# A quantised feed-forward on one core: padded inner chunks, a new order of stages, merged block scales

## The chip, the core and the metric

The kernel runs on one core of one Trainium2 chip. The metric is device time in microseconds (us) from launch to end, the median of several executions. The engines are named as the profile names them: PE (TensorE, matrix products; PEld is its weight load), DVE (VectorE), ACT (ScalarE), POOL (GpSimd), SP (SyncE, which issues the transfers here).

## The reference

Two layers, each attention and then feed-forward, on x of shape [4, 2048, 256] in float32. Only the last block, the quantised feed-forward of layer 1, is touched:

```python
# BLOCK = 16, H = 256, I = 704
def fp4_quant_dequant(x):                 # per block of 16 along the last dim
    scale = max(max|x_block| / 6, 1e-12)
    xn = x / scale
    q = GRID[searchsorted(MID, |xn|)] * sign(xn) * scale
def fp4_linear(x, w): return fp4_quant_dequant(x) @ fp4_quant_dequant(w).T
gate = fp4_linear(h, w_gate);  y = fp4_linear(h, w_up)     # 256 -> 704 each
out  = x + gb * fp4_linear(silu(gate) * y, w_down)         # 704 -> 256
# h = layernorm(x) * (1 + cb) + sb
```

## The kernel before

x stays in SBUF as 64 tiles of 128 rows by 256 (T = 64, TB = 16 tiles per batch, B = 4). `feedforward1` first quantises and turns the weights (w_gu: gate and up side by side, 1408 columns; w_down: 704 inner rows in 6 chunks of 128, the last one 64 rows), then sends the 64 tiles through a software pipeline. Each engine has a program of its own, in the order written; engines meet only at semaphores. A `Tiles` semaphore counts tiles: `ready(eng, g)` waits until tile g is done, `before(eng, g, n)` until tile g-n is done, so that a buffer is free. On DVE an `Order` object puts a wait behind each instruction that it is called on, so the next one starts after its end.

The work on tile g, in the order of its dependencies:

- ACT `x_normal` (normalise) and POOL `x_modulate` (multiply, then add: `h`);
- DVE `x_scale`: block maxima of h, scale, reciprocal, a factor, then xn = h * inv; ACT `x_absolute` (xa); DVE `x_round`: two roundings into xt, then xq = xt * scale;
- PE `turn_x` (2 transposes into PSUM), ACT `x_turn` (xT to SBUF), PE `gate_up` in thirds of 512, 512 and 384 columns;
- ACT `gate` (silu), DVE `h_scale`: act_h = up * silu, maxima, scale, reciprocal, factor, hn; ACT `h_absolute` (ha); DVE `h_round` (two roundings into ht); POOL `h_rescale` (hq);
- PE `turn_h` (6 transposes), ACT `h_turn` (three copies into hT), PE `down` (6 products over chunks), DVE `residual`, SP stores the tile.

`stream` lays these out with lags: in step s a stage with lag n treats tile s-n. It writes the first batch out and puts the other three into a loop of three turns, 16 tiles each. The order in a step is that of the list given to `stream`; for ACT it is

```python
stream(Order(act, None), TB, [(0, x_normal), (2, x_turn), (4, h_turn), (1, x_absolute), (3, h_absolute), (2, gate)])
```

and for DVE x_round (lag 2), h_round (4), residual (5), x_scale (1), h_scale (3). POOL also makes `w_gated` (w_down times the gate of the batch) once per batch. Every matmul in float32 is two PE instructions with a weight load each.

Of the kernel before, what the change touches and what calls it, by code (L numbers as in the profile page):

```python
# [15 lines left out]
ALU = mybir.AluOpType  # L16
# [3 lines left out]
P = 128  # L20
# [1427 lines left out]
def feedforward1(core, out):  # L1448

    nc, d = core.nc, core.dram  # L1450
    with ExitStack() as ctx:
# [10 lines left out]
        hq = sb("hq", [P, 2, FI])  # L1462
        xT = sb("xT", [P, 2, C, P])
        hT = sb("hT", [P, 2, FC, P])
        amax, scale, inv = sb("amax", [P, FI // QB]), sb("scale", [P, 2, FI // QB]), sb("inv", [P, FI // QB])
        xq, xn, xa, xt = sb("xq", [P, 2, D]), sb("xn", [P, 2, D]), sb("xa", [P, 2, D]), sb("xt", [P, D])
        xamax, xscale, xinv = sb("xamax", [P, D // QB]), sb("xscale", [P, 2, D // QB]), sb("xinv", [P, D // QB])
# [8 lines left out]
        hT_begun, modulated_x = sem("hT_begun"), sem("modulated_x")  # L1476
# [8 lines left out]
        LAST = FI - (FC - 1) * P  # L1485

# [7 lines left out]
        @block.sync  # L1494
        def _(sp):
            for i, (name, r, m, n) in enumerate(W):
                if i >= 2:
                    sp.wait_ge(w_normed, i - 1)
                if i >= 1:
                    sp.wait_ge(loaded, 16 * i)  # L1500
                sp.dma_start(w_raw[0:m, i % 2, 0:n], d[name][r:r + m, :]).then_inc(loaded, 16)
            held = Held(sp, core.sem("f1_queue_turns"))
            with sp.Fori(0, B) as b:
                with sp.Fori(0, TB) as t:
                    x_ready.ready(sp, b * TB + t)
                    held()
                    sp.dma_start(out[b, bass.ds(t * P, P), :], core.x[:, b * TB + t, :]).then_inc(stored, 16)
            sp.wait_ge(stored, 16 * T)

        @block.scalar  # L1510
        def _(act):
# [49 lines left out]

            def h_absolute(b, t):
                g = b * TB + t
                h_normed.ready(act, g)
                h_rounded.before(act, g, 2)
                h_abs.done(act.activation(ha[:, t % 2, :], hn[:, t % 2, :], ACT.Abs, scale=MAGIC))  # L1566

            def h_turn(b, t):
                g = b * TB + t
                h_turned.ready(act, g)  # L1570
                out_summed.before(act, g, 2)
                act.activation(hT[:, t % 2, 0:4, :], ps[:, 6, :].rearrange("p (c n) -> p c n", c=4), ACT.Copy  # L1572
                               ).then_inc(hT_begun, 1)
                act.activation(hT[:, t % 2, 4, :], ps[:, 7, 0:P], ACT.Copy).then_inc(hT_begun, 1)
                hT_ready.done(act.activation(hT[0:LAST, t % 2, 5, :], ps[0:LAST, 7, P:2 * P], ACT.Copy))  # L1575

            stream(Order(act, None), TB, [(0, x_normal), (2, x_turn), (4, h_turn), (1, x_absolute), (3, h_absolute), (2, gate)])

        @block.vector
        def _(dve):  # L1580
            order = Order(dve, o_sem)
            for s in (x_normed, x_quant, h_normed, h_rounded, x_ready):
                s.start(dve)

# [210 lines left out]
```

## Time and profile before

| | |
|---|---|
| time, median of 3 runs | 4521.84 us (4520.92 to 4523.11) |
| the profiled execution | 4526.76 us, span of its instructions 4524.9 us |
| mean granted TensorE clock | 0.946 of full speed |
| PE busy over the span | 4094.1 us (90%) |
| DVE busy | 3719.4 us (82%) |
| ACT busy | 2948.2 us (65%) |
| POOL busy | 541.0 us (12%) |
| DMA | 205.65 MB, mean 45 GB/s |

The shares are means over all stages; `feedforward1` is the last of them. Its tiles begin at about 3898 us of the span. How much of an engine's idle time counts is read from the waits inside this stage.

### The profile page before, as it was taken

The page shows a single profiled execution, that of the slowest core. Times are in us where ns is not written, and L with a number is a line of the kernel's source. Part 1 is how long each engine was busy: PE and PEld are TensorE (multiplying, and loading weights), DVE is VectorE, ACT ScalarE, POOL GpSimd, SP SyncE. Part 2 cuts the span into 40 slices and gives each one's busy share as a digit, 9 for nine tenths or more (in the row PEclk, how much of TensorE's full clock was granted, in tenths as well). Part 3 has the DMA queues.
Part 4 walks back from the last instruction along what each step waited for, and adds up shares of the span by engine and source line. Part 5 has one row for each costly group of instructions (what it writes and reads, how often), then busy time and mean ns, then how long its engine had stood idle before and what let it go on. Part 6 is the DMA issues. An engine that isn't in the chain of part 4 may idle for free. (4 is left out here: it accounts for less than half of the span.)

```text
span 4524.9 us, 62919 instructions
## 1 busy us (share of the span) xinstructions
PE 4094.1 (90%) x21308; PEld 1452.5 (32%) x21308; DVE 3719.4 (82%) x4679; ACT 2948.2 (65%) x5625; POOL 541.0 (12%) x624
## 2 busy tenths in 40 slices
PE   7776568879999999999999999999999997599998
PEld 4544224512222222222223222223222222255555
DVE  7676784588888888888887888887888882899998
ACT  3443555637888876888886888886888885333333
POOL 1222333300000000000000000000000000133332
PEclk9888668979999999999999999999999999799999
DMA  3000003511111211111111121111121210000000
GB/s 113 1 0 0 0 0 133 181 44 51 55 50 54 55 52 43 54 53 53 54 50 43 53 54 53 54 53 46 49 55 50 53 48 15 23 15 15 14 14 16
DMA packets 260697, 205.65 MB, mean 45 GB/s; under 512 B 169403, under 2 KB 221377, under 8 KB 259396
## 3 DMA queue, kind: packets, MB, share of 16 engines
q1 hardware_dynamic: 260420, 202.16, 15.4%
q8 instruction: 149, 2.44, 0.2%
q14 instruction: 128, 1.05, 0.1%
HBM read 142.32 MB, written 59.24 MB: 45 GB/s over the span
## 5 line engine op out<-in xcount | busy, mean ns | idle before, releaser
L1241 DVE TENSOR_REDUCE a_halves<-ps 128x1 f32<-128x1024 f32 x2048 | 2414.3, 1217 | 309.0 <-PE ps L1351 305.0
L1328 ACT ACTIVATE a_prob<-ps 128x512 f32<-128x512 f32 x4096 | 2215.2, 599 | 557.6 <-PE ps L1375 557.6
L1375 PE MATMUL ps<-a_qs,a_ks 98*128 98x512 bf16 x4096 | 1262.9, 385 | 16.1 <-ACT a_prob L1328 5.9
L1393 PE MATMUL ps<-a_prob,a_vh 128*32 128x512 f32 x8192 | 1092.7, 605 | 0.7 <-ACT a_prob L1328 0.7
L1375 PEld LDWEIGHTS ps<-a_qs,a_ks 98*128 98x128 bf16 x4096 | 323.9, 97 | 1301.7 <-ACT a_prob L1328 938.0
L1351 PE MATMUL ps<-a_km,a_qm 48*128 48x512 bf16 x4096 | 666.3, 389 | 78.2 <-DVE a_halves L1241 51.6
L1708 PE MATMUL ps<-f_w_gu,f_xT 128*128 128x512 f32 (+1 forms) x768 | 334.3, 572 | 32.4 <-ACT f_xT L1553 32.4
L1351 PEld LDWEIGHTS ps<-a_km,a_qm 48*128 48x128 bf16 x4096 | 183.6, 93 | 456.1 <-issue 217.4
L1290 POOL CAST a_top_hi<-a_top 128x16 bf16<-128x16 f32 x64 | 12.7, 198 | 2509.6 <-DVE a_top L1244 2509.6
L1393 PEld LDWEIGHTS ps<-a_prob,a_vh 128*32 128x32 f32 x8192 | 161.2, 108 | 418.1 <-issue 415.6
L1572 ACT ACTIVATE f_hT<-ps 128x512 f32<-128x512 f32 x64 | 38.2, 597 | 287.4 <-PE ps L1719 287.4
L1730 PE MATMUL ps<-f_w_gated,f_hT 128*128 (+3 forms) x768 | 193.3, 394 | 2.0 <-ACT f_hT L1575 2.0
L1708 PEld LDWEIGHTS ps<-f_w_gu,f_xT 128*128 128x128 f32 x768 | 137.4, 192 | 160.3 <-issue 95.6
L1730 PEld LDWEIGHTS ps<-f_w_gated,f_hT 128*128 128x128 f32 (+1 forms) x768 | 136.5, 190 | 62.5 <-issue 24.9
L1665 POOL TENSOR_TENSOR f_hq<-f_ht,f_scale 128x704 f32<-128x704 f32 x64 | 88.7, 1387 | 394.6 <-DVE f_ht L1436 389.8
L782 DVE SCALAR_TENSOR_TENSOR f_gT<-f_relu,f_w,f_gT 128x512 f32<-128x512 f32 x112 | 109.8, 980 | 11.7
L1039 PE MATMUL ps<-p_hT,p_w_qk 128*128 128x512 f32 x256 | 114.4, 600 | 0.0
L941 DVE TENSOR_TENSOR p_rest<-ps,p_parts 128x512 f32<-128x512 f32 x64 | 42.6, 683 | 86.0 <-ACT p_parts L998 86.0
L733 PE MATMUL ps<-a_mix,a_qT 128*128 128x136 f32 x256 | 69.7, 373 | 45.1 <-DVE a_qT L548 36.9
L871 PE MATMUL ps<-f_w_gated,f_gT 128*128 (+1 forms) x128 | 62.9, 585 | 49.0 <-DVE x L789 45.2
L201 DVE BATCH_NORM_STATS2 bns<-x 128x6 f32<-128x256 f32 (+1 forms) x256 | 93.5, 413 | 9.3 <-DMA x<-in_L_attn_x 6.4
L1566 ACT ACTIVATE f_ha<-f_hn 128x704 f32<-128x704 f32 x64 | 50.6, 790 | 60.3 <-DVE f_hn L1629 60.3
(199 smaller groups left out, 3532.3 us busy)
## 6 DMA issues: line engine op xcount, KB each, us to landing
qk_parts<-p_parts SPq DMA_DIRECT2D x64, 384.0 KB, 2.9
a_qm<-qk_parts SPq DMA_DIRECT2D x128, 128.0 KB
a_km<-qk_parts SPq DMA_DIRECT2D x128, 128.0 KB
o_rows<-a_o_raw SPq DMA_DIRECT2D x64, 256.0 KB, 11.5
a_qs<-qk_parts SPq DMA_DIRECT2D x64, 192.0 KB
a_ks<-qk_parts SPq DMA_DIRECT2D x64, 192.0 KB
x<-in_L_attn_x SPq DMA_DIRECT2D x4, 2048.0 KB, 14.8
v_rows<-p_v SPq DMA_DIRECT2D x16, 512.0 KB, 3.8
```

The source lines that it names most:

```text
L201: order.eng.bn_stats(core.bns[:, g, :], core.x[:, g, :]).then_inc(order.sem, 1)
L733: pe.matmul(out_ps[j % 2][:, c, :], qT[:, p, c, j * P:(j + 1) * P], mix[:, c, :], start=True, stop=True)
L782: relu_used.done(dve.scalar_tensor_tensor(gT[:, q % 2, :], relu[:, j, :], w2[:, j:j + 1], gT[:, q % 2, :], ALU.mult, ALU.add))
L1039: ins = pe.matmul(ps[:, 2 + i, :], w_qk[:, c, i * P:(i + 1) * P], hT[:, q % 2, c, :], start=(c == 0), stop=(c == C - 1))
L1241: step_read.done(dve.tensor_reduce(halves[:, n % 2, index // 2, index % 2:index % 2 + 1], wide, AX_X, ALU.max))
L1328: units_out.done(act.activation(prob[:, g % 2, q, :], ps[:, u % S_BANKS, :], ACT.Exp, scale=0.25))
L1351: ins = pe.matmul(slot[:, q, :], qm[a:a + MROWS, n % RING, t * P:(t + 1) * P], km[a:a + MROWS, n % RING, key:key + GN], start=True, stop=True)
L1375: units_in.done(pe.matmul(ps[:, u % S_BANKS, :], ks[0:ROWS + 2, n % RING, t * P:(t + 1) * P], qs[0:ROWS + 2, n % RING, q * GN:(q + 1) * GN ...
L1393: ins = pe.matmul(ps[32 * q:32 * q + 32, 3, :], vh[:, n % 2, t, :], prob[:, t % 2, q, :], start=(t == 0), stop=(t == TB - 1))
L1665: h_quant.done(pool.tensor_tensor(blocks(hq[:, p, :]), blocks(ht[:, p, :]), by_block(scale[:, p, :]), ALU.mult))
L1708: ins = pe.matmul(gu_ps[p][:, a:e], xT[:, p, c, :], w_gu[:, c, a:e], start=(c == 0), stop=(c == C - 1))
L1730: ins = pe.matmul(ps[:, 7, D:2 * D], hT[0:k, p, c, :], w_gated[0:k, b, c, :], start=(c == 0), stop=(c == FC - 1))
```

## The change

All of it lies in `feedforward1`.

- `stream` is gone from this block: the 71 steps (T + 7) are written out, without a loop.
- The lags change. Before: x_round and turn_x 2, h_scale 3, h_round, turn_h and down 4, residual 5. After: x_round 2, turn_x and gate_up and gate 3, hidden 4 (the first part of h_scale), h_round 5, turn_h 6, down and residual 7.
- DVE: the small scale instructions of x and h become one set on 60 columns (16 + 44). The product xq = xt * scale moves to POOL (`x_rescale`).
- hq has 768 columns, the last 64 zero, and the last 64 rows of w_gated's last chunk are zero: all six chunks are 128 rows.
- turn_h is split into 4 transposes and, after two thirds of gate and up, 2 more; both go through one PSUM bank. ACT copies them with two instructions, not three. `down` comes ahead of them, for the tile before.

```diff
-        hq = sb("hq", [P, 2, FI])
+        hq = sb("hq", [P, 2, FC * P])
+        X_NORMAL, X_SCALE, X_ROUND, X_TURN, H_SCALE, H_ROUND, H_TURN, DOWN, RESIDUAL = 0, 1, 2, 3, 4, 5, 6, 7, 7
...
-            stream(Order(act, None), TB, [(0, x_normal), (2, x_turn), (4, h_turn), (1, x_absolute), (3, h_absolute), (2, gate)])
+            def h_turn_rest(g):
+                h_turned.ready(act, 2 * g + 1)
+                hT_ready.done(act.activation(hT[:, g % 2, 4:6, :], ps[:, 6, 0:2 * P].rearrange("p (c n) -> p c n", c=2), ACT.Copy))
+
+            for s in range(STEPS):
+                at(s - X_NORMAL, x_normal)
+                at(s - X_TURN, x_turn)
+                at(s - H_TURN, h_turn)
+                at(s - X_SCALE, x_absolute)
+                at(s - H_SCALE, h_absolute)
+                at(s - H_TURN, h_turn_rest)
+                at(s - X_TURN, gate)
...
+            dve.memset(w_gated[LAST:P, :, FC - 1, :], 0.0).then_inc(padded, 1)
+            dve.memset(hq[:, :, FI:FC * P], 0.0).then_inc(padded, 1)
...
+            def hidden(g):
                 silu_ready.ready(dve, g)
                 h_normed.ready(dve, g - 1)
+                gu_used.done(dve.tensor_tensor(act_h[:, :], gu_ps[g % 2][:, FI:GU], silu[:, g % 2, :], ALU.mult))
+                gu_used.ready(dve, g)
+                order(dve.tensor_reduce(amax[:, XB:XB + HB], blocks(act_h[:, :]), AX_X, ALU.max, apply_absolute_value=True))
+
+            def scales(s):
...
+                if has_x:
+                    h_ready.ready(dve, xg)
+                    order(dve.tensor_reduce(amax[:, 0:XB], blocks(h[:, xg % 2, :]), AX_X, ALU.max, apply_absolute_value=True))
+                if 2 <= xg < T + 2:
+                    x_quant.ready(dve, xg - 2)
+                if 2 <= hg < T + 2:
+                    h_quant.ready(dve, hg - 2)
+                order(dve.tensor_scalar(scale[:, p, lo:hi], amax[:, lo:hi], 1.0 / 6.0, 1e-12, ALU.mult, ALU.max))
+                order(dve.reciprocal(inv[:, lo:hi], scale[:, p, lo:hi]))
+                order(dve.tensor_scalar(inv[:, lo:hi], inv[:, lo:hi], 1.0 - 2.0 ** -23, None, ALU.mult))
+                if has_h:
+                    h_normed.done(dve.tensor_tensor(blocks(hn[:, hg % 2, :]), blocks(act_h[:, :]), by_block(inv[:, XB:XB + HB]),
+                                                    ALU.mult))
+                if has_x:
+                    x_normed.done(dve.tensor_tensor(blocks(xn[:, xg % 2, :]), blocks(h[:, xg % 2, :]), by_block(inv[:, 0:XB]),
+                                                    ALU.mult))
+                    x_normed.ready(dve, xg)
...
-            stream(order, TB, [(2, x_round), (4, h_round), (5, residual), (1, x_scale), (3, h_scale)])
+            for s in range(STEPS):
+                at(s - H_SCALE, hidden)
+                at(s - X_ROUND, x_round)
+                at(s - RESIDUAL, residual)
+                at(s - H_ROUND, h_round)
+                if X_SCALE <= s < T + H_SCALE:
+                    scales(s)
...
+            def x_rescale(g):
+                p, sp_ = g % 2, (g + X_SCALE) % 2
+                x_rounded.ready(pool, g)
+                x_turned.before(pool, g, 2)
+                x_quant.done(pool.tensor_tensor(blocks(xq[:, p, :]), blocks(xt[:, p, :]), by_block(scale[:, sp_, 0:XB]), ALU.mult))
...
-            stream(Order(pool, None), TB, [(4, h_rescale), (0, x_modulate), (1, gate_weights)])
+            for s in range(STEPS):
+                at(s - X_ROUND, x_rescale)
+                at(s - H_ROUND, h_rescale)
+                at(s - X_NORMAL, x_modulate)
+                if s % TB == 1 and s < T:
+                    if s == 1:
                         pool.wait_ge(w_kept, W_TURNS)
+                    gate_weights(s // TB)
...
-            stream(Order(pe, None), TB, [(2, turn_x), (2, gate_up(0)), (2, gate_up(1)), (4, turn_h), (2, gate_up(2)), (4, down)])
+            for s in range(STEPS):
+                at(s - X_TURN, turn_x)
+                at(s - DOWN, down)
+                at(s - H_TURN, turn_h)
+                at(s - X_TURN, lambda g: gate_up(g, (0, 1)))
+                at(s - H_TURN, turn_h_rest)
+                at(s - X_TURN, lambda g: gate_up(g, (2,)))
```

**Two places in the order of instructions.** First ACT in the steady part of the tiles: one step of before, from xa (of x, the absolute values) round to the next xa. f_hT is the turned hidden tile, f_silu the gate.

```order
L1547 ACTIVATE f_xa<-f_xn 128x256
L61 REGISTER_ALU
L1566 ACTIVATE f_ha<-f_hn 128x704
L1560 ACTIVATE f_silu<-ps 128x704
L61 REGISTER_ALU
L1540 ISA
L1540 ACTIVATE f_norm<-x,shift,rstd 128x256
L1553 ACTIVATE f_xT<-ps 128x256
L1572 ACTIVATE f_hT<-ps 128x512
L1574 ACTIVATE f_hT<-ps 128x128
L1575 ACTIVATE f_hT<-ps 64x128
```

ACT in the same place of the changed kernel:

```order
L1550 ACTIVATE f_xa<-f_xn 128x256
L1566 ACTIVATE f_ha<-f_hn 128x704
L1575 ACTIVATE f_hT<-ps 128x256
L1561 ACTIVATE f_silu<-ps 128x704
L1544 ACTIVATE f_norm<-x,shift,rstd 128x256
L1555 ACTIVATE f_xT<-ps 128x256
L1571 ACTIVATE f_hT<-ps 128x512
```

f_silu still stands behind f_xa and f_ha, and one copy of f_hT stands between now. The register instructions went with the loop.

Second DVE, steady part. Before, from xn (of x) to hn (of the hidden values): f_act_h, which reads f_silu, comes right behind f_xn, and its scales behind it.

```order
L1613 TENSOR_TENSOR f_xn<-f_h,f_xinv 128x256
L1626 TENSOR_TENSOR f_act_h<-ps,f_silu 128x704
L85 REGISTER_ALU
L1424 TENSOR_REDUCE f_amax<-f_act_h 128x44
L85 REGISTER_ALU
L1425 TENSOR_SCALAR f_scale<-f_amax 128x44
L85 REGISTER_ALU
L1426 RECIPROCAL f_inv<-f_scale 128x44
L85 REGISTER_ALU
L1427 TENSOR_SCALAR f_inv<-f_inv 128x44
L85 REGISTER_ALU
L1629 TENSOR_TENSOR f_hn<-f_act_h,f_inv 128x704
```

DVE in the changed kernel, from the merged scales to the rounding of x:

```order
L1638 TENSOR_SCALAR f_scale<-f_amax 128x60
L1639 RECIPROCAL f_inv<-f_scale 128x60
L1640 TENSOR_SCALAR f_inv<-f_inv 128x60
L1642 TENSOR_TENSOR f_hn<-f_act_h,f_inv 128x704
L1645 TENSOR_TENSOR f_xn<-f_h,f_inv 128x256
L1621 TENSOR_TENSOR f_act_h<-ps,f_silu 128x704
L1623 TENSOR_REDUCE f_amax<-f_act_h 128x44
L1435 SCALAR_TENSOR_TENSOR f_xt<-f_xa,f_xn 128x256
```

f_xn is now the last instruction of a step and f_act_h the first of the next.

## Rows read from the trace of the kernel before

**Rows 1.** Busy time by stretch: length, then each engine (x instructions), PEclk, DMA

```profile
4250.00:4300.00 50.00, 47.49 (x175) 27.70 (x173) 47.78 (x92) 19.66 (x44) 14.84 (x15) 1.00 0.04 13
```

**Rows 2.** Timeline of DVE, one tile: start, length, instruction

```profile
4238.10 0.88 DVE L1626 TENSOR_TENSOR f_act_h<-ps,f_silu 128x704 f32<-128x704 f32 x1
4239.02 0.89 DVE L1424 TENSOR_REDUCE f_amax<-f_act_h 128x44 f32<-128x704 f32 x1
4239.94 0.18 DVE L1425 TENSOR_SCALAR f_scale<-f_amax 128x44 f32<-128x44 f32 x1
4240.16 0.43 DVE L1426 RECIPROCAL f_inv<-f_scale 128x44 f32<-128x44 f32 x1
...
4240.84 0.89 DVE L1629 TENSOR_TENSOR f_hn<-f_act_h,f_inv 128x704 f32<-128x704 f32 x1
...
4242.56 0.42 DVE L1441 TENSOR_TENSOR f_xq<-f_xt,f_xscale 128x256 f32<-128x256 f32 x1
...
4243.82 0.89 DVE L1436 SCALAR_TENSOR_TENSOR f_ht<-f_ha,f_ht 128x704 f32<-128x704 f32 x1
4244.63 0.42 DVE L1640 TENSOR_TENSOR x<-ps,x 128x256 f32 x1
4244.97 0.41 DVE L1424 TENSOR_REDUCE f_xamax<-f_h 128x16 f32<-128x256 f32 x1
4245.41 0.93 DVE L1425 TENSOR_SCALAR f_xscale<-f_xamax 128x16 f32<-128x16 f32 x1
4246.37 0.25 DVE L1426 RECIPROCAL f_xinv<-f_xscale 128x16 f32<-128x16 f32 x1
...
4247.05 0.42 DVE L1613 TENSOR_TENSOR f_xn<-f_h,f_xinv 128x256 f32<-128x256 f32 x1
4247.40 0.88 DVE L1626 TENSOR_TENSOR f_act_h<-ps,f_silu 128x704 f32<-128x704 f32 x1
```

**Rows 3.** Timeline of PE, the same stretch; idle time ahead in brackets

```profile
4240.52 3.00 PE L1730 MATMUL ps<-f_w_gated,f_hT 128*128 x12
4243.45 0.44 PE L1698 MATMUL ps<-ident,f_xq 128*128 128x128 f32 x2
4244.36 3.70 PE L1708 MATMUL ps<-f_w_gu,f_xT 128*128 128x512 f32 x8 [0.47 <-ACT f_xT L1553]
```

**Rows 4.** Timeline of POOL, the same tile

```profile
4244.92 1.39 POOL L1665 TENSOR_TENSOR f_hq<-f_ht,f_scale 128x704 f32<-128x704 f32 x1 [6.15 <-DVE f_ht L1436]
4247.17 0.90 POOL L1658 TENSOR_TENSOR f_h<-f_h,mod 128x256 f32<-128x256 f32 x1 [0.18 <-POOL f_h L1655]
```

**Rows 5.** Timeline of ACT, one step

```profile
4239.42 0.60 ACT L1572 ACTIVATE f_hT<-ps 128x512 f32<-128x512 f32 x1 [4.45 <-PE ps L1719]
...
4240.23 0.41 ACT L1547 ACTIVATE f_xa<-f_xn 128x256 f32<-128x256 f32 x1
4241.77 0.79 ACT L1566 ACTIVATE f_ha<-f_hn 128x704 f32<-128x704 f32 x1 [1.12 <-DVE f_hn L1629]
4242.46 0.74 ACT L1560 ACTIVATE f_silu<-ps 128x704 f32<-128x704 f32 x1
...
4243.92 0.38 ACT L1553 ACTIVATE f_xT<-ps 128x256 f32<-128x256 f32 x1 [0.23 <-PE ps L1698]
```

**Rows 6.** Timeline of the first tiles, DVE beside POOL's w_gated

```profile
3901.54 2.88 POOL L1671 TENSOR_TENSOR f_w_gated<-f_w_down,mod 128x1280 f32<-128x1280 f32 x1
3901.64 3.05 DVE L1613 TENSOR_TENSOR f_xn<-f_h,f_xinv 128x256 f32<-128x256 f32 x1
```

**Rows 7.** The first and the last f_act_h of 64

```profile
3915.18 0.89 DVE L1626 TENSOR_TENSOR f_act_h<-ps,f_silu 128x704 f32<-128x704 f32 x1 [3.33 <-ACT f_silu L1560]
...
4509.09 0.88 DVE L1626 TENSOR_TENSOR f_act_h<-ps,f_silu 128x704 f32<-128x704 f32 x1
```

**Rows 8.** Timeline of PE where a turn of the loop begins

```profile
4185.15 0.43 PE L1698 MATMUL ps<-ident,f_xq 128*128 128x128 f32 x2 [1.71 <-DVE f_xq L1441]
```

**Rows 9.** Busy time just behind that, columns as in the first group

```profile
4187.06:4190.47 3.41, 3.41 (x5) 1.35 (x4) 3.25 (x7) 0.00 (x0) 2.88 (x3) 0.50 0.11 38
```

More of the change, by code:

```diff
@@ L1501, in _ @@
                 sp.dma_start(w_raw[0:m, i % 2, 0:n], d[name][r:r + m, :]).then_inc(loaded, 16)
[L1502 to L1507, printed above, removed]
+            for g in range(T):
+                b, t = g // TB, g % TB
+                x_ready.ready(sp, g)
+                sp.dma_start(out[b, t * P:(t + 1) * P, :], core.x[:, g, :]).then_inc(stored, 16)
             sp.wait_ge(stored, 16 * T)
@@ L1564, in h_absolute, with h_turn @@
                 h_normed.ready(act, g)
                 h_rounded.before(act, g, 2)
[L1566 to L1570, printed above, removed]
+                h_abs.done(act.activation(ha[:, g % 2, :], hn[:, g % 2, :], ACT.Abs, scale=MAGIC))
+            def h_turn(g):
+                h_turned.ready(act, 2 * g)
                 out_summed.before(act, g, 2)
[L1572 to L1575, printed above, removed]
@@ L1633, in h_round, with x_round @@
+            def x_round(g):
+                x_abs.ready(dve, g)
+                x_quant.before(dve, g, 2)
+                fp4_round(order, xn[:, g % 2, :], xa[:, g % 2, :], xt[:, g % 2, :], None, None, x_rounded.done)
+            def h_round(g):
                 h_abs.ready(dve, g)
                 h_quant.before(dve, g, 2)
[L1635 to L1638 removed]
+                fp4_round(order, hn[:, g % 2, :], ha[:, g % 2, :], ht[:, g % 2, :], None, None, h_rounded.done)
@@ L1722, in down, with turn_h @@
-            def down(b, t):
-                g, p = b * TB + t, t % 2
-                hT_ready.ready(pe, g)
-                pe.wait_ge(hT_begun, 2 * (g + 1))
-                if t == 0:
+                if 2 in thirds:
+                    gu_summed.done(ins)
+            def turn_h(g):
+                p = g % 2
+                h_quant.ready(pe, g)
+                hT_ready.before(pe, 2 * g + 1, 2)
+                if g == 0:
+                    pe.wait_ge(padded, 2)
+                for c in range(4):
+                    ins = pe.transpose(ps[:, 6, c * P:(c + 1) * P], hq[:, p, c * P:(c + 1) * P], core.ident[:, :])
+                h_turned.done(ins)
@@ L1727, in down, with turn_h_rest @@
+            def turn_h_rest(g):
+                p = g % 2
+                hT_ready.ready(pe, 2 * g)
+                for c in range(4, FC):
+                    ins = pe.transpose(ps[:, 6, (c - 4) * P:(c - 3) * P], hq[:, p, c * P:(c + 1) * P], core.ident[:, :])
+                h_turned.done(ins)
+            def down(g):
+                p, b = g % 2, g // TB
+                hT_ready.ready(pe, 2 * g + 1)
+                x_ready.before(pe, g, 1)
+                if g % TB == 0:
                     pe.wait_ge(gated, 2 * (b + 1))
```

128 lines of the change are left out of this document (48 added, 80 removed).

## The prediction, on record before the changed kernel ran

> **What bounds the kernel now.** Only the last block changes, so I read its stretch alone. The busy times by stretch come first [rows 1]: in 50 us of steady tiles PE is busy 47.49 and DVE 47.78 us, ACT only 19.66 and POOL 14.84. Two engines look full at once. The timeline says why. On DVE [rows 2] one f_act_h starts at 4238.10 and the next at 4247.40: 9.30 us a tile, with no idle time, each instruction 0.03 us behind the end of the one before where it waits for it (4239.02 + 0.89, then 4239.94), and 0.08 us ahead of that end where it doesn't (4243.82 + 0.89, then 4244.63). PE's only idle piece in its step is 0.47 us, waiting for ACT's f_xT [rows 3]. From the first f_act_h to the last [rows 7] it is (4509.09 - 3915.18) / 63 = 9.43 us a tile; the 0.13 us over 9.30 is what the turns of the loop and the making of w_gated cost.
>
> One of DVE's instructions is much too long: f_xscale, 128x16, takes 0.93 us, where the same operation on 44 columns takes 0.18 [rows 2]. POOL's f_hq runs from 4244.92 for 1.39 us, to 4246.31 [rows 4], and f_xscale ends at 4246.34. So such a DVE instruction stands still while POOL works on SBUF.
>
> The other thing to see is ACT's order. It has 60% idle time, yet an instruction whose input is ready can wait: f_xn ended on DVE some two us before f_xa began at 4240.23, because f_hT stood ahead of it and waited for PE until 4239.42 [rows 5]. ACT goes through its list strictly.
>
> **The change, part by part: DVE's own work.** One step of the changed order, with the durations of before [rows 2], starting at f_act_h = 0. f_act_h 0.88, ends 0.88. Maxima 0.89, ends 1.80. Two roundings of x (0.42 each, as f_xq), end 2.25 and 2.70. Residual 0.42, without a wait, ends 3.04. Two roundings of the hidden tile, 0.89 each: 3.85 and 4.77. Maxima of x, 0.41: 5.10. Scale 0.18: 5.32. Reciprocal on 60 columns: 0.43 for 44 and 0.25 for 16 give 0.53 by a straight line: 5.88. Factor 0.18: 6.10. f_hn 0.89: 7.02. f_xn 0.42: 7.36. Against 9.30 this drops f_xq (about 0.35 in pitch), one set of three small instructions, and the 0.75 that f_xscale stood still. **DVE's own work is 7.36 us.** That is the gain, and PE gains too: its 0.47 wait is covered by `down`, and the 64-row weight loads go.
>
> **The wait that the change adds.** In step s ACT does f_xa of tile s-1, f_ha of s-4, a copy of f_hT, and only then the gate f_silu of s-3. That f_xa waits for f_xn, which is now the *last* instruction of DVE's step s. And DVE's step s+1 *begins* with f_act_h of tile s-3, which needs exactly that f_silu. So DVE stands idle while ACT does four instructions in a row, in every step. From f_xn's end: 0.04 to ACT (4240.84 + 0.89, then f_ha 4241.77 [rows 2, 5]); f_xa 0.41 less 0.10 overlap (f_ha 4241.77 + 0.79, f_silu 4242.46); f_ha 0.79 less 0.10; the copy of 256 columns 0.38 as f_xT, less 0.10; f_silu 0.74; 0.06 back (f_xT ends 4244.30, PE starts 4244.36 [rows 3, 5]). Sum 0.04 + 0.31 + 0.69 + 0.28 + 0.74 + 0.06 = **2.12 us**. Before, this ring did not exist: f_silu was used by the last third of DVE's next step, so ACT's list had most of a step in hand. What is queued behind the waiting f_act_h on DVE is the whole step, and behind ACT's waiting f_xa are f_silu, f_norm and f_xT, for which PE waits. The floor of a step is 7.36 + 2.12 = 9.48 us, already above 9.43.
>
> The Trainium skill's page "TensorE: Matmul & The Clock Gate", section "Architectural detail", calls the queues of ScalarE and VectorE strict FIFO, which speaks against this order; by it f_silu cannot overtake f_xa, and the sum stands at the step worked out below, while with overtaking the 2.12 would fall away. The trace agrees [rows 5].
>
> **POOL in DVE's way.** The price is not for the scale instructions alone [rows 6]: f_xn, two SBUF inputs, 0.42 us long otherwise, took 3.05, ending 0.27 after POOL's w_gated. So a blocked instruction does about 0.15 us of its work and finishes the rest after POOL's end. Now the step again:
> - f_hq starts 0.21 after the rounding (4243.82 + 0.89, then 4244.92), so at 4.98, and ends at 6.37. The merged scale instruction would start at 5.13, as the residual no longer stands between; it ends at 6.40 in place of 5.32: **+1.08**. It can't be much less.
> - x_rescale, new on POOL, starts at 2.70 + 0.21 = 2.91, just before the first hidden rounding at 2.96. Its price: 1.39 x 256/704 = 0.50 us at the least, 0.90 at most (f_h on as many columns [rows 4]). With 0.50 the rounding ends at 3.41 + 0.89 - 0.15 = 4.15, **+0.30**; at most +0.70, and 0 if DVE gets in first.
> - POOL's two instructions on h follow f_hq, the second starting 0.18 after the first. Its 0.90 [rows 4] is with f_xn in its way. It now meets f_hn, waits until that is through, and then stands ahead of f_xn: f_hn ends about 8.1, POOL about 8.7 (0.58 more), f_xn at 8.95 in place of 8.44: **+0.51**; 0 if f_xn goes first.
>
> DVE's step is 7.36 + 1.08 + 0.30 + 0.51 = 9.25 us, between 8.44 and 9.65, and the period is 9.25 + 2.12 = **11.37 us** (10.56 to 11.77).
>
> The Trainium skill's page "SBUF — State Buffer", section "SBUF: two separate sides", has the same pair of ports as an exclusive lock that goes to whichever instruction starts first. By it POOL, started before f_xn, gets it first, and the sum is 11.37; were it the other way, 10.86. The two lengths [rows 6] agree that the later one waits in full; no row of before has three in line.
>
> **PE and its clock.** PE's step is 9.30 now. From its transposes at 4243.45 to gate and up at 4244.36 [rows 3] it is 0.91, of which about 0.2 is work, so at most 8.6 is left, less what the 64-row loads cost; it can't bound 11.37. Its `down` starts when the last f_hT copy is done, about 0.6 before DVE's step begins; 12 instructions in 3.00 us [rows 3] end at 2.4, and the residual at 2.62 just finds its sum. But PE now stands idle some 3 us in one piece in each step (11.37 - 8.6 and more). Behind a piece of 1.71 us [rows 8] the granted clock was 0.50, 1.2 of 2.4 GHz, a little later [rows 9]. `down` comes right behind the new idle piece; wholly at half clock its 2.6 us of streaming take 5.2, and the residual and all behind it on DVE come up to 2.4 us late. Slow stretches also fill the idle time, which ends them. From 0 to 2.4, I take 0.3 a step, since a slow stretch mostly has gate and up to cover, which have two us to spare.
>
> **The rest.** The memsets lie beside the first weight loads: nothing. Filling the pipe takes one short step more, about 2 us. From the last f_act_h to the end it is 4524.9 - 4509.09 = 15.8 us; two steps later for down, with ACT's and POOL's chain bare, make it about 21: +5. The turns of the loop are in the 9.43 and go. w_gated, once a batch, 2.88 us on POOL, can stop f_xn: 0 to 9 us in all, taken as 0 and kept for the range.
>
> **Sum.** 63 x (11.37 + 0.30 - 9.43) = 141, + 7 = 148. On the profiled execution's 4526.8 that is 4675; the median of the runs lies 4.9 lower: **4670 us**, slower by 3.3%.
>
> **The rivals.**
> - *POOL hardly meets DVE beyond f_hq* (x_rescale fits, f_xn goes first, the clock holds), or f_hq costs less too: period 10.0 to 10.56, so 4565 to 4600. For it: the order among three was never seen. 0.15.
> - *The clock decides*: `down` at half in nearly every step, period 12.6 to 13.7: 4730 to 4800. For it the 1.71 us piece; against it that slow work fills the gap. 0.14.
> - *Faster: the ring does not close.* Mechanism: f_silu gets out before f_xn, so ACT's 2.12 us lie beside DVE's work. Then DVE's 9.25 is the step: 63 x (9.25 - 9.43) + 7 = -4; with POOL's 0.81 gone too, 8.44: -55, about 4467. It decides where the ring costs under about 0.1 us a step beside a DVE step of 9.25, or under 0.9 beside 8.44. Against it: the order of ACT, and its wait behind f_hT [rows 5]. 0.07.
> - *The change does not do what it says*: POOL costs nothing at all, gain and ring cancel at the floor, 9.48: 63 x 0.05 + 7 = +10, 4532. Against it f_xscale's 0.93. 0.04.
>
> **How the numbers follow.** The forecast's own case holds 0.60. Faster by over 0.2% (about what a measurement of this kernel can tell from no change) 0.06, within 0.2% 0.02, slower 0.92. The range, 4580 to 4740, takes the forecast's case, the upper half of the first rival and the edge of the second.
>
> **What would show it.** On DVE an idle piece of some 2.1 us ahead of every f_act_h, put down to ACT's f_silu; on ACT the run f_xa, f_ha, f_hT, f_silu without a break behind f_xn; DVE busy around 80% of the stretch; scale on 60 columns near 1.26 us; f_xn near 0.9; PE idle 3 us before `down`, with the granted clock below 1 there. A DVE without that idle piece would prove the ring wrong; f_xn at 0.42 and the rounding at 0.89 would prove POOL's part wrong.

## The result and the profile after

The changed kernel takes 4664.3 us (median of 4, 4661.45 to 4670.48) beside 4522.5 of the kernel before: 1.0315 times as long, 95% interval 1.0301 to 1.0328. It is slower, by about what was forecast. Its profiled execution has a span of 4659.9 us.

The stretch of `feedforward1`, from its first weight load to the end, in the busy times by stretch (columns as in [rows 1]; the tiles' middle first):

```profile
4250.00:4300.00 50.00, 38.41 (x133) 24.81 (x134) 36.35 (x54) 16.25 (x34) 14.82 (x18) 0.93 0.03 11
3832.90:4659.90 827.00, 605.20 (x2084) 378.89 (x2084) 615.34 (x955) 232.66 (x499) 236.86 (x264) 0.90 0.04 13
```

The same stretch of the kernel before:

```profile
3845.50:4524.90 679.40, 586.45 (x2084) 336.21 (x2084) 619.17 (x1200) 241.38 (x563) 203.41 (x200) 0.94 0.05 16
```

Where DVE was busy 47.78 of 50 us [rows 1] it is now busy 36.35, and PE 38.41: neither is full. The stage is 827.0 - 679.4 = 147.6 us longer. The span grew by only 135.0, since in this profile the code ahead of the stage, which nobody touched, ended 12.6 us sooner (3832.9 beside 3845.5). That part varies: in the profiles shown here it ends between 3824.7 and 3845.8. So the stage (from its first weight load to the end of the span) is compared below where a few us matter; it stands on one profiled execution of each kernel.

One step of the changed kernel, timeline of DVE from f_act_h to the next, to be held against [rows 2]:

```profile
4276.70 0.89 DVE L1621 TENSOR_TENSOR f_act_h<-ps,f_silu 128x704 f32<-128x704 f32 x1 [2.13 <-ACT f_silu L1561]
...
4279.35 0.42 DVE L1661 TENSOR_TENSOR x<-ps,x 128x256 f32<-128x256 f32 x1
...
4279.69 1.19 DVE L1435 SCALAR_TENSOR_TENSOR f_ht<-f_ha,f_hn 128x704 f32<-128x704 f32 x1
4280.92 0.89 DVE L1436 SCALAR_TENSOR_TENSOR f_ht<-f_ha,f_ht 128x704 f32<-128x704 f32 x1
...
4282.17 1.15 DVE L1638 TENSOR_SCALAR f_scale<-f_amax 128x60 f32<-128x60 f32 x1
...
4283.36 0.53 DVE L1639 RECIPROCAL f_inv<-f_scale 128x60 f32<-128x60 f32 x1
...
4284.15 1.36 DVE L1642 TENSOR_TENSOR f_hn<-f_act_h,f_inv 128x704 f32<-128x704 f32 x1
4285.42 0.41 DVE L1645 TENSOR_TENSOR f_xn<-f_h,f_inv 128x256 f32<-128x256 f32 x1
...
4287.97 0.89 DVE L1621 TENSOR_TENSOR f_act_h<-ps,f_silu 128x704 f32<-128x704 f32 x1 [2.13 <-ACT f_silu L1561]
```

And POOL, PE and ACT in the same step, which answer to [rows 4], [rows 3] and [rows 5]:

```profile
4279.52 0.62 POOL L1696 TENSOR_TENSOR f_xq<-f_xt,f_scale 128x256 f32<-128x256 f32 x1 [6.03 <-DVE f_xt L1436]
...
4281.89 1.39 POOL L1689 TENSOR_TENSOR f_hq<-f_ht,f_scale 128x704 f32<-128x704 f32 x1 [1.75 <-DVE f_ht L1436]
...
4282.81 1.46 PE L1742 MATMUL ps<-f_w_gu,f_xT 128*128 128x384 f32 x4
4283.23 0.72 POOL L1680 TENSOR_TENSOR f_h<-f_norm,mod 128x256 f32<-128x256 f32 x1
...
4284.03 0.72 POOL L1682 TENSOR_TENSOR f_h<-f_h,mod 128x256 f32<-128x256 f32 x1
...
4285.87 0.42 ACT L1550 ACTIVATE f_xa<-f_xn 128x256 f32<-128x256 f32 x1 [5.92 <-DVE f_xn L1645]
4286.19 0.77 ACT L1566 ACTIVATE f_ha<-f_hn 128x704 f32<-128x704 f32 x1
4286.87 0.36 ACT L1575 ACTIVATE f_hT<-ps 128x256 f32<-128x256 f32 x1
4287.14 0.75 ACT L1561 ACTIVATE f_silu<-ps 128x704 f32<-128x704 f32 x1
```

The step is 4287.97 - 4276.70 = 11.27 us. Two things make it. DVE stands idle 2.13 us ahead of f_act_h, put down to f_silu, and on ACT the four instructions f_xa, f_ha, f_hT, f_silu run without a break from f_xn's end at 4285.83. And three of DVE's instructions are long while POOL works: the rounding 1.19 behind POOL's f_xq (4279.52 to 4280.14), f_scale 1.15 up to f_hq's end (4283.28), f_hn 1.36 around POOL's second instruction on h (4284.03).

In three steps POOL makes w_gated, and f_xn stands still for most of it:

```profile
4246.78 3.53 POOL L1699 TENSOR_TENSOR f_w_gated<-f_w_down,mod 128x1280 f32<-128x1280 f32 x1
4247.49 3.10 DVE L1645 TENSOR_TENSOR f_xn<-f_h,f_inv 128x256 f32<-128x256 f32 x1
```

And near the end of the program one `down` is almost twice as long as the 2.86 us of the others:

```profile
4641.91 5.49 PE L1770 MATMUL ps<-f_w_gated,f_hT 128*128 128x256 f32 x12 [4.28 <-ACT f_hT L1575]
```

The granted clock over this `down` is 0.50.

### The profile page after: what moved, and what is told of

It reads as the page before. It is cut to its first block and busy times, and to the rows that moved or that the text cites. A ratio compares the mean times of both kernels' runs of the same rounds, so it can differ in the third digit from the quotient of the medians.

```text
span 4659.9 us, 61223 instructions
## 1 busy us (share of the span) xinstructions
PE 4100.6 (88%) x21308; PEld 1485.7 (32%) x21308; DVE 3715.5 (80%) x4434; ACT 2939.2 (63%) x5561; POOL 574.9 (12%) x688
## 3 DMA queue, kind: packets, MB, share of 16 engines
q1 hardware_dynamic: 260420, 202.16, 14.9%
## 5 line engine op out<-in xcount | busy, mean ns | idle before, releaser
L1770 PE MATMUL ps<-f_w_gated,f_hT 128*128 128x256 f32 x768 | 224.2, 452 | 158.9 <-ACT f_hT L1575 158.9
L1290 POOL CAST a_top_hi<-a_top 128x16 bf16<-128x16 f32 x64 | 12.6, 196 | 2509.1 <-DVE a_top L1244 2509.1
L1550 ACT ACTIVATE f_xa<-f_xn 128x256 f32<-128x256 f32 x64 | 26.6, 416 | 361.8 <-DVE f_xn L1645 361.8
L1770 PEld LDWEIGHTS ps<-f_w_gated,f_hT 128*128 128x128 f32 x768 | 166.0, 223 | 201.2 <-ACT f_hT L1575 174.5
L1621 DVE TENSOR_TENSOR f_act_h<-ps,f_silu 128x704 f32<-128x704 f32 x64 | 57.1, 892 | 138.9 <-ACT f_silu L1561 138.9
L782 DVE SCALAR_TENSOR_TENSOR f_gT<-f_relu,f_w,f_gT 128x512 f32<-128x512 f32 x112 | 107.5, 960 | 11.7
```

The source lines that it names most:

```text
L782: relu_used.done(dve.scalar_tensor_tensor(gT[:, q % 2, :], relu[:, j, :], w2[:, j:j + 1], gT[:, q % 2, :], ALU.mult, ALU.add))
L1621: gu_used.done(dve.tensor_tensor(act_h[:, :], gu_ps[g % 2][:, FI:GU], silu[:, g % 2, :], ALU.mult))
L1770: ins = pe.matmul(ps[:, 7, D:2 * D], hT[:, p, c, :], w_gated[:, b, c, :], start=(c == 0), stop=(c == FC - 1))
```

## The experiments

Times are medians; each ratio is against runs of the kernel before on the same chip, with its 95% interval. The kernel before has other medians on other chips (4517.1 to 4526.1 us), so two experiments are compared by their ratios or by their stages. A plain step is one of the usual length of its kernel, 11.27 us in the changed kernel. "Per tile" is the distance from the first to the last f_act_h, over 63; it is 9.43 us before and 11.58 after.

**Gate first.** The ring taken apart on ACT.

```diff
+                at(s - H_TURN, h_turn_rest)
+                at(s - X_TURN, gate)
                 at(s - X_SCALE, x_absolute)
                 at(s - H_SCALE, h_absolute)
-                at(s - H_TURN, h_turn_rest)
-                at(s - X_TURN, gate)
```

> Edit: in ACT's list the last copy of f_hT and the gate f_silu stand ahead of f_xa and f_ha; all else as in the changed kernel. Theory (the ring: f_xn, f_xa, f_ha, f_hT, f_silu, f_act_h lie in a row): f_act_h finds f_silu ready, its idle 2.13 us a step goes, and what is left is DVE's own step with POOL in its way, 9.14 us in an undisturbed step of the trace, so 9.1 to 9.5 a tile in place of 11.58 and a time of 4510 to 4535 us. PE's idle piece shrinks below 1.7 us and the granted clock stays at 1. Rival (POOL's collisions and the half clock make the loss, the idle piece on DVE only shows it): f_act_h starts earlier but the step stays above 10.5 us, time over 4600.

Measured 4511.8 us, ratio 0.9982 (0.9970 to 0.9994), 9.26 us per tile. ACT and DVE in its timeline:

```profile
4236.73 0.76 ACT L1561 ACTIVATE f_silu<-ps 128x704 f32<-128x704 f32 x1 [0.91 <-PE ps L1742]
...
4237.02 1.36 DVE L1642 TENSOR_TENSOR f_hn<-f_act_h,f_inv 128x704 f32<-128x704 f32 x1
4238.31 0.41 DVE L1645 TENSOR_TENSOR f_xn<-f_h,f_inv 128x256 f32<-128x256 f32 x1
...
4238.75 0.89 DVE L1621 TENSOR_TENSOR f_act_h<-ps,f_silu 128x704 f32<-128x704 f32 x1
```

f_silu is done at 4237.49, before f_xn; f_act_h follows f_xn at once, and the step is DVE's own 9.17 us, POOL's collisions and all. Two lines moved give back the whole 150 us: 2.10 us in each plain step, 132 us, and the rest from the steps of a low clock (see PE filled) and the shorter end, which go with the idle time. The rival, that the collisions and the clock make the loss by themselves, falls.

**f_ha last.** One instruction of four out of the ring.

```diff
                 at(s - X_SCALE, x_absolute)
-                at(s - H_SCALE, h_absolute)
                 at(s - H_TURN, h_turn_rest)
                 at(s - X_TURN, gate)
+                at(s - H_SCALE, h_absolute)
```

> Edit: only f_ha moves behind the gate in ACT's list, so that one instruction of four leaves the ring. Theory: the step falls by f_ha's share of the ring, 0.77 less 0.10 overlap = 0.67 us, in all 63 steps: 42 us, so 4622 us, and f_act_h's idle time falls from 2.13 to about 1.46 us. Rival (what bounds the step is not ACT's chain but PE, whose down waits for the copy of f_hT and starts late at half clock): less than half of that, over 4640; the copy of f_hT comes 0.67 earlier too, so PE's idle piece also shrinks.

Measured 4603.4 us, 1.0190 (1.0165 to 1.0215): by the ratios 57 us less than the changed kernel, where 42 were expected. The step did what was said:

```profile
4241.29 0.89 DVE L1621 TENSOR_TENSOR f_act_h<-ps,f_silu 128x704 f32<-128x704 f32 x1 [1.46 <-ACT f_silu L1561]
...
4251.89 0.89 DVE L1621 TENSOR_TENSOR f_act_h<-ps,f_silu 128x704 f32<-128x704 f32 x1 [1.46 <-ACT f_silu L1561]
```

Idle 1.46 in place of 2.13, the step 10.60 in place of 11.27. The stage is 57 us shorter: 0.67 x 63 = 42, 7 from a shorter end (19.1 us from the last f_act_h, not 26.1), and the other 8 are steps of a low clock (see PE filled). Apart from w_gated's steps and those right behind them, 10 steps here are over 0.2 us longer than the plain one, 7.8 us in all, and 21 in the changed kernel, 16.8 us.

**PE filled.** Idle PE given useless work.

```diff
                 at(s - X_TURN, turn_x)
+                if 0 <= s - DOWN < T:
+                    x_ready.before(pe, s - DOWN, 1)
+                    for _ in range(5):
+                        pe.matmul(ps[:, 7, 0:D], core.ident[:, :], w_gu[:, 0, 0:D], start=True, stop=True)
                 at(s - DOWN, down)
```

> Edit: five extra float32 products of 256 columns, results unused, stand between the transposes of x and down on PE, in the piece in which it waits for f_hT. Nothing waits for them and they leave the output as it is; 10 instructions of 0.216 us are 2.2 us at full clock. Theory (the idle piece lets the granted clock fall, and then down and the residual come late in about every third step, some 12 us in all besides w_gated's steps): the clock stays at 1, the steps of about 12 us become 11.27, time 4645 to 4656 us. Rival (the clock is not what makes those steps long): the extra work costs nothing or delays down, time 4664 or more.

Measured 4648.0 us, 1.0286 (1.0259 to 1.0313); stage 813.1, 13.9 us shorter than with less work. The two intervals of the whole time overlap (1.0301 to 1.0328 in the changed kernel), so the gain rests on the stage and its steps. Busy times over the tiles, the changed kernel first:

```profile
3898.00:4640.00 742.00, 577.90 (x1997) 362.52 (x1995) 558.42 (x818) 211.48 (x436) 225.34 (x252) 0.93 0.03 11
```

The kernel with PE filled:

```profile
3898.00:4640.00 742.00, 686.12 (x2662) 457.71 (x2662) 568.64 (x828) 214.63 (x443) 228.77 (x256) 0.98 0.04 12
```

The granted clock goes from 0.93 to 0.98. In the changed kernel 22 of the 63 steps take 11.7 to 12.5 us; here 3 do, each right behind one of w_gated's. The distance from the first to the last f_act_h is 17.1 us shorter, and 3 us of that are lost again at the end. What such a step looks like in the changed kernel:

```profile
4264.01 4.33 PE L1770 MATMUL ps<-f_w_gated,f_hT 128*128 128x256 f32 x12 [2.08 <-ACT f_hT L1575]
...
4268.38 0.42 DVE L1661 TENSOR_TENSOR x<-ps,x 128x256 f32<-128x256 f32 x1 [0.95 <-PE ps L1770]
```

`down` takes 4.33 us, not 2.86, the granted clock over most of it is 0.53 on the mean, as the next row has it, and the residual waits 0.95 us.

```profile
4265.00:4268.40 3.40, 3.40 (x11) 2.65 (x10) 2.34 (x5) 0.37 (x2) 0.62 (x1) 0.53 0.02 5
```

Not every idle piece is followed by this: `down` at 4287.29 had 2.81 us of idle PE ahead of it, ran at a granted clock of 1.00 and took 2.86 us; the next, at 4298.56, had 2.81 us as well and took 4.54 us at 0.62.

**Hidden later.** DVE's list turned so that a step begins with work that is ready.

```diff
-                at(s - H_SCALE, hidden)
                 at(s - X_ROUND, x_round)
-                at(s - RESIDUAL, residual)
                 at(s - H_ROUND, h_round)
+                at(s - H_SCALE, hidden)
                 if X_SCALE <= s < T + H_SCALE:
                     scales(s)
+                at(s - RESIDUAL, residual)
```

> Edit: DVE's list in a step becomes x_round, h_round, hidden, scales, residual (it was hidden, x_round, residual, h_round, scales); ACT's list stays, with f_xa and f_ha ahead of the gate. Theory: while ACT does its four instructions DVE has the roundings (2.6 us) to do, so nothing waits for f_silu; and f_hq on POOL now runs beside f_act_h, which reads PSUM, and the maxima, which have one input, so that it stops nobody. DVE's step is then about 7.4 to 8.2 us and PE, 8.2 to 8.4 us, becomes the bound: 63 x (8.3 - 11.58) = -207, time 4440 to 4470 us, faster than before the change by 1 to 2%. Rival (the ring is not a matter of DVE's order, or POOL's collisions just move): 9.2 us or more a tile, 4515 or more.

Measured 4446.9 us, 0.9849 (0.9823 to 0.9876), 8.25 us per tile, stage 612.7: faster than the kernel before by 1.5%. Its timeline, POOL beside DVE:

```profile
4233.34 1.39 POOL L1689 TENSOR_TENSOR f_hq<-f_ht,f_scale 128x704 f32<-128x704 f32 x1 [0.83 <-DVE f_ht L1436]
...
4233.51 0.89 DVE L1621 TENSOR_TENSOR f_act_h<-ps,f_silu 128x704 f32<-128x704 f32 x1 [0.25 <-ACT f_silu L1561]
...
4234.44 0.89 DVE L1623 TENSOR_REDUCE f_amax<-f_act_h 128x44 f32<-128x704 f32 x1
...
4235.81 0.46 DVE L1638 TENSOR_SCALAR f_scale<-f_amax 128x60 f32<-128x60 f32 x1
...
4237.09 0.89 DVE L1642 TENSOR_TENSOR f_hn<-f_act_h,f_inv 128x704 f32<-128x704 f32 x1
```

f_hq lies beside f_act_h (its up values come from PSUM) and the maxima, and both keep their 0.89. That the maxima have one SBUF input only is not enough to explain it, since f_scale has one too and did stand still. f_scale is 0.46 where it was 1.15 (0.19 with POOL short, below). The wait of 0.25 us ahead of f_act_h is one of 11, 9.7 us in all; in the changed kernel it was 138.9 us in 64.

**Small w_gated**, on top of hidden later.

```diff
-                if s % TB == 1 and s < T:
+                if 1 <= s % TB <= FC and s < T:
                     if s == 1:
                         pool.wait_ge(w_kept, W_TURNS)
-                    gate_weights(s // TB)
+                    gate_weights(s // TB, s % TB - 1)
```

> Edit: on top of hidden-later, w_gated is made in six pieces of 256 columns, one a step in steps 1 to 6 of a batch, in place of one of 1280 and one of 256 columns in a single step. Theory (the 3.5 us piece on POOL stops f_xn and lengthens three steps by 2.8 us each; a piece of 0.72 us fits beside an instruction that does not need the ports, or in the 0.2 to 0.3 us that DVE has to spare): the three steps of 11 us become 8.2 to 8.5, so 6 to 8 us less than hidden-later, 4436 to 4442 us. Rival (the pieces collide in six steps each and lose as much): no change against hidden-later.

Measured 4441.0 us, 0.9828 (0.9811 to 0.9845), 8.22 per tile, stage 609.5. The three steps of 11 us are gone (the longest is 8.83), yet the stage is only 3 us shorter, and the two intervals overlap: against hidden later this gain is not shown. Its ratio is the lowest measured.

**x_rescale short.** POOL scales 16 of the 256 columns of x; the other 240 of xq stay zero, so most of the scaling of x is left out.

```diff
-                x_quant.done(pool.tensor_tensor(blocks(xq[:, p, :]), blocks(xt[:, p, :]), by_block(scale[:, sp_, 0:XB]), ALU.mult))
+                x_quant.done(pool.tensor_tensor(blocks(xq[:, p, 0:QB]), blocks(xt[:, p, 0:QB]), by_block(scale[:, sp_, 0:1]), ALU.mult))
```

> Edit: the changed kernel, but POOL's x_rescale does 16 columns of 256, the rest of xq stays zero: it leaves out most of the scaling of x. Theory (x_rescale, 0.62 us, stops the first hidden rounding on DVE, 1.20 us long in place of 0.88): that rounding falls back to 0.88, the step by 0.32, 63 steps 20 us, so about 4644 us. Rival (the ring or PE's down bounds the step anyway): 4664 us. In steps where down comes late at half clock the rounding starts late and the gain is not there, so 12 to 20 us.

Measured 4648.5 us, 1.0273 (1.0255 to 1.0290); stage 812.1, 14.9 shorter. On DVE the first hidden rounding is whole again, the step is 10.96 us in place of 11.27, and the rest is as it was:

```profile
4264.59 0.88 DVE L1435 SCALAR_TENSOR_TENSOR f_ht<-f_ha,f_hn 128x704 f32<-128x704 f32 x1
...
4266.76 1.15 DVE L1639 TENSOR_SCALAR f_scale<-f_amax 128x60 f32<-128x60 f32 x1
...
4268.73 1.37 DVE L1643 TENSOR_TENSOR f_hn<-f_act_h,f_inv 128x704 f32<-128x704 f32 x1
```

**POOL short.** All of POOL's work in a tile on 16 columns, so most of the modulation and of the rescaling is left out; ACT writes f_norm straight into h.

```diff
-                pool.tensor_tensor(h[:, p, :], norm[:, p, :], core.mod[:, b, CB, :], ALU.mult).then_inc(modulated_x, 1)
+                pool.tensor_tensor(h[:, p, 0:QB], h[:, p, 0:QB], core.mod[:, b, CB, 0:QB], ALU.mult).then_inc(modulated_x, 1)
...
+                h_quant.done(pool.tensor_tensor(blocks(hq[:, p, 0:QB]), blocks(ht[:, p, 0:QB]), by_block(scale[:, sp_, XB:XB + 1]),
```

> Edit: the changed kernel, but every instruction of POOL in a tile (the two on h, f_hq, x_rescale) does 16 columns only, so most of the modulation and of the rescaling is left out; w_gated stays. Theory (DVE's own work 7.36 us and the ring 2.12 us add up to the floor of a step, all above it is POOL in DVE's way and the clock): f_scale 0.2, f_hn 0.89, first rounding 0.88, step 9.48 us in most steps, about 9.7 on the mean with w_gated and some slow steps: 63 x (9.7 - 11.58) = -118, 4535 to 4555 us, so no faster than the kernel before even with POOL all but gone. Rival (something else than the ports, such as PE's down, holds DVE): above 10.3 us a step, over 4590.

Measured 4546.4 us, 1.0047 (1.0030 to 1.0064), 9.62 per tile. DVE in two places of one step:

```profile
4244.69 0.89 DVE L1623 TENSOR_TENSOR f_act_h<-ps,f_silu 128x704 f32<-128x704 f32 x1 [2.13 <-ACT f_silu L1562]
...
4249.85 0.19 DVE L1640 TENSOR_SCALAR f_scale<-f_amax 128x60 f32<-128x60 f32 x1
...
4250.87 0.89 DVE L1644 TENSOR_TENSOR f_hn<-f_act_h,f_inv 128x704 f32<-128x704 f32 x1
...
4254.23 0.89 DVE L1623 TENSOR_TENSOR f_act_h<-ps,f_silu 128x704 f32<-128x704 f32 x1 [2.13 <-ACT f_silu L1562]
```

The step is 9.54 us, the floor of the forecast (9.48) almost to the number, and the ring's 2.13 us stand in it unchanged. No step outside w_gated's and those behind them is over 0.2 us longer than that. Even with POOL out of the way the changed order is no faster than the kernel before.

**Before, padded.** One part of the change alone.

```diff
-                    ins = pe.matmul(ps[:, 7, D:2 * D], hT[0:k, p, c, :], w_gated[0:k, b, c, :], start=(c == 0), stop=(c == FC - 1))
+                    ins = pe.matmul(ps[:, 7, D:2 * D], hT[:, p, c, :], w_gated[:, b, c, :], start=(c == 0), stop=(c == FC - 1))
```

> Edit: the kernel before, with only the padding of the change: hq of 768 columns, zero rows in the last chunk of w_gated, all six chunks 128 rows on PE and ACT. Theory: PE's step falls from 9.33 by the cost of switching to 64 rows, about 0.3 us, to some 9.0, but DVE's 9.30 stays, so nothing is gained in a step beyond 0.03: within 5 us of the kernel before. Rival (PE bounds it): 63 x 0.3 = 19 us less.

Measured 4525.9 us, 1.0000 (0.9990 to 1.0010), 9.43 per tile. Whole chunks alone buy nothing, as DVE's 9.30 stays. Whether PE itself got faster is hidden behind DVE: from the start of `down` to the next transposes it is 2.85 us here, and in hidden later 2.59. This kernel, PE:

```profile
4249.92 2.83 PE L1731 MATMUL ps<-f_w_gated,f_hT 128*128 x12
4252.77 0.44 PE L1701 MATMUL ps<-ident,f_xq 128*128 128x128 f32 x2
```

Hidden later, PE:

```profile
4232.74 2.76 PE L1770 MATMUL ps<-f_w_gated,f_hT 128*128 128x256 f32 x12
...
4235.33 0.60 PE L1753 MATMUL ps<-ident,f_hq 128*128 128x128 f32 x4
```

**Before, padded, DVE reordered.** The lesson of hidden later, put on the old lags.

```diff
-            stream(order, TB, [(2, x_round), (4, h_round), (5, residual), (1, x_scale), (3, h_scale)])
+            stream(order, TB, [(2, x_round), (4, h_round), (3, h_scale), (1, x_scale), (5, residual)])
```

> Edit: the kernel before with the padding (as in before-padded) and DVE's list in a step reordered: x_round, h_round, h_scale, x_scale, residual; the loop, the lags and x_rescale on DVE stay as before. Theory: with f_hq beside f_act_h and the maxima, f_xscale no longer stands still for 0.75 us, so DVE's step falls from 9.30 to about 8.5; then PE bounds with about 9.05 (down 2.59 in place of 2.85, where it now waits for f_xq), 63 x (9.05 - 9.30) = -16 us; the turns of the loop stay. So 4505 to 4515 us beside 4526 of before. Rival (the 64-row switch costs PE nothing, it is bound at 9.3 whatever DVE does): within 5 us of before.

A miss by far: 4652.1 us, 1.0277 (1.0260 to 1.0295), 11.45 per tile. The timeline shows a second ring:

```profile
4245.81 0.42 DVE L1642 TENSOR_TENSOR x<-ps,x 128x256 f32 x1
4246.28 0.87 PE L1721 MATMUL ps<-ident,f_hq 128*128 128x128 f32 x6 [2.49 <-DVE x L1642]
...
4247.27 0.60 ACT L1572 ACTIVATE f_hT<-ps 128x512 f32<-128x512 f32 x1 [7.24 <-PE ps L1721]
...
4248.08 0.43 ACT L1547 ACTIVATE f_xa<-f_xn 128x256 f32<-128x256 f32 x1
...
4248.54 0.43 DVE L1435 SCALAR_TENSOR_TENSOR f_xt<-f_xa,f_xn 128x256 f32<-128x256 f32 x1 [2.31 <-ACT f_xa L1547]
```

The old turn_h shares a PSUM bank with `down` and waits for the residual. With the residual last in DVE's step, PE's transposes, ACT's copies and f_xa come behind it, and DVE's next step begins with f_xt, which needs f_xa.

**Before, residual kept.**

```diff
-            stream(order, TB, [(2, x_round), (4, h_round), (3, h_scale), (1, x_scale), (5, residual)])
+            stream(order, TB, [(2, x_round), (4, h_round), (5, residual), (3, h_scale), (1, x_scale)])
```

> Edit: as before-padded-reordered, but the residual stays where it was, behind h_round; DVE's list is x_round, h_round, residual, h_scale, x_scale. It tells apart two causes of that kernel's 11.35 us a tile. Theory (a ring of its own: PE's turn of the hidden tile waits for the residual, ACT's copies of f_hT wait for PE, f_xa stands behind them, and DVE's next step begins with the rounding of x, which needs f_xa; with the residual last in the list they lie in a row): with the residual early the 2.3 us of idle time ahead of f_xt shrink to the 0.5 us that f_xa takes behind f_xn, so 9.0 to 9.2 us a tile and 4505 to 4520 us. Rival (what cost it was h_scale ahead of x_scale, not the residual): still over 10.5 us a tile, over 4590.

Measured 4520.7 us, 0.9999 (0.9987 to 1.0011). The cause of the miss is the residual: with it early the 2 us a tile are gone, and h_scale still stands ahead of x_scale. But the gain hoped for is not there either: most steps are 9.20 us (9.30 before), and the mean is 9.43 again.

```profile
4244.77 0.42 DVE L1435 SCALAR_TENSOR_TENSOR f_xt<-f_xa,f_xn 128x256 f32<-128x256 f32 x1 [0.48 <-ACT f_xa L1547]
...
4252.36 0.17 DVE L1425 TENSOR_SCALAR f_xscale<-f_xamax 128x16 f32<-128x16 f32 x1
```

f_xscale no longer stands still (0.17 us where it was 0.93), and f_xt waits 0.48 us for f_xa, since f_xn is last in the step. Most of the gain was exchanged for that wait. The remaining 0.10 us of a step goes mostly where w_gated is made: those three steps are 12.1 us beside 10.8 before.

**Small w_gated, f_ha last.** The second edit of ACT's list, on the fastest version.

```diff
                 at(s - X_SCALE, x_absolute)
-                at(s - H_SCALE, h_absolute)
                 at(s - H_TURN, h_turn_rest)
                 at(s - X_TURN, gate)
+                at(s - H_SCALE, h_absolute)
```

> Edit: on top of small-w_gated, f_ha behind the gate in ACT's list, the same edit that took 61 us off the changed kernel. Theory: with hidden later nothing waits for ACT's list any more, PE bounds at 8.2 us, so the edit is worth nothing: within 6 us of small-w_gated (4441). Rival (ACT's chain still adds to the step, since f_xa, f_ha and the gate still follow f_xn): 10 us or more less.

Measured 4465.9 us, 0.9875 (0.9857 to 0.9894), 8.56 per tile: by the ratios 21 us slower than small w_gated (the intervals do not overlap), where no change was expected.

```profile
4250.06 0.89 DVE L1435 SCALAR_TENSOR_TENSOR f_ht<-f_ha,f_hn 128x704 f32<-128x704 f32 x1 [0.72 <-ACT f_ha L1566]
```

With hidden later the hidden rounding is the third instruction of DVE's step, f_ha is what it needs, and f_ha now comes behind the gate: f_ht waits 0.72 us. The same edit took 57 us off the changed kernel, where f_act_h was first.

## Why the prediction was right, and where not

The time, 4664.3, lies 6 us from the forecast 4670. The ring and its size hold; one step, who is stopped in POOL's third collision, failed, two terms were mis-sized, and one was missing, the shorter first and last steps. That the sum came so close is luck in part, as the last point shows.

- **The ring, 2.12 us.** Measured 2.13 in each undisturbed step, in the order named. Gate first took it out and returned the stage to 673.5 us (679.4 before); f_ha last shortened it by exactly its share; POOL short left it alone. It is not PE's path: the residual, which needs `down`, began in the plain step without a wait. Shown. The Trainium skill's page "TensorE: Matmul & The Clock Gate", section "Architectural detail", with its strict FIFO for ScalarE, agrees: the gate's products ended at 4284.27 (4282.81 + 1.46 on PE), and f_silu, behind f_xa, began at 4287.14.
- **DVE's own work, 7.36 us.** POOL short has 9.54 - 2.13 = 7.41. Shown.
- **POOL in DVE's way, 1.89 us.** Measured 11.27 - 2.13 - 7.41 = 1.73. f_scale cost 1.15 - 0.18 = 0.97 for 1.08; x_rescale 0.31 for 0.30, the same 0.31 by which x_rescale short shortened the step.
- **The third collision failed as a step.** The prediction had POOL's second instruction start 0.18 us after the first, meet f_hn, and then stop f_xn, which would be near 0.9 us. In place of that POOL started at 4284.03, 0.12 ahead of f_hn; f_hn was stopped and took 1.36, and f_xn its plain 0.41. The gap on POOL was 0.08, not 0.18. The price was 0.47 for the 0.51 forecast, by another way: luck. The loop is not what made the gap longer before, since the first batch, which stands outside the loop, has it too:

```profile
3961.73 0.90 POOL L1658 TENSOR_TENSOR f_h<-f_h,mod 128x256 f32<-128x256 f32 x1 [0.18 <-POOL f_h L1655]
```

What the kernel before has between the two in every batch, and the changed one has not, is `held()`, an increment of a semaphore by an instruction of its own. That this is the cause was not tested.
- **The Trainium skill's "SBUF — State Buffer", section "SBUF: two separate sides"**, gives the ports to whichever starts first, and that rule holds in this step as it came: POOL ahead of f_hn, f_hn stopped. It was the start times put into it that were wrong. That f_xn would be the victim fell with them.
- **The clock, 0.3 us a step.** The 22 long steps are 17.5 us over as many plain ones, 0.28 a step. PE filled took 17.1 us off the same 63 steps (0.27 a step), 13.9 off the stage. Mechanism and size hold.
- **w_gated, taken as 0.** Mis-sized: three steps of the changed kernel are 13.95 us, 2.68 more than the plain one, 8 us in all, in which f_xn takes 3.10 us in place of 0.41. The steps right behind them are longer too (12.95, 11.98 and 13.08 us); the two over 12.5 add another 3.5 us, so 11.5 in all, above the 0 to 9 that was kept for the range.
- **The ends, +7.** Mis-sized as well: 26.1 us from the last f_act_h to the end beside 15.8, so +10.3 for +5 (one `down` there takes 5.49 us, at half clock), and +1.4 for +2 at the start.
- **The signs.** PE's idle piece ahead of `down` was 2.81 us for some 3. f_xn near 0.9 did not come (0.41), and DVE was busy 558.42 of 742 us of the tiles, 75%, for around 80%.
- **The sum.** 63 x (11.584 - 9.427) = 135.9, + 1.4 + 10.3 = 147.6 us in the stage; the forecast had 148. Four errors cancel in it. Over the 63 steps the plain step was 0.10 us shorter than forecast (-6.3) and the clock cost 17.5 for 18.9 (-1.4); w_gated added 11.5; and the first and last steps, in which the pipe fills and empties, are shorter than the plain one by 9.3 in all, a term that the forecast did not have. That is -5.5, and the ends were 4.7 over. The median came out at +142; the code ahead of the stage, which nobody touched, varies by more than the difference.

What made the two later misses (before, padded, DVE reordered; small w_gated, f_ha last) is the same kind of chain that made the forecast right: I had looked at one ring and not written down the others.

## What to carry to other kernels

For in-order engines write down, for each instruction that another engine waits for, what stands ahead of it in its own list and what *that* waits for; if the way comes back to the last instruction of a step and its user is the first of the next, the whole way is added to every step, whatever was saved inside it. The remedy is cheap when the consumer's step can begin with work that is ready, and only if no other ring closes by it, as one did in before, padded, DVE reordered. And a collision between two engines can be removed, without leaving work out, by laying the instruction of the one beside instructions of the other that it was not seen to stop: here POOL's f_hq beside f_act_h and the maxima.

## What the runs showed of the hardware

- Useless work made the stage shorter: 320 extra float32 products, two PE instructions each, took 13.9 us off it. Without them `down` ran in about every third step partly at a granted clock near 0.5 (4.33 us for 2.86, behind an idle piece of 2.1 us).
- With most of POOL's work left out (POOL short) the changed kernel fell by 121 us by the ratios, to 4546.4, though POOL was busy only 14.8 of 50 us: what counts is not how busy it is but which DVE instructions it meets (1.73 us a step, 109 us over 63 steps; the steps of a low clock went too).
- A DVE instruction that POOL held up was done almost at once behind it: f_scale on 60 columns, 0.19 us long alone, ended 0.04 us after f_hq (4282.17 + 1.15 beside 4281.89 + 1.39).
